# Eight tables looked up by matmul in place of seven, and the operand of the pair products laid out by field, in a DLRM tower on one core

## The chip, the cores and the metric

The kernel runs on one core of a Trainium2 chip. The time is device microseconds of one execution; a kernel's time is the median of its runs. The profile is of one further execution, and its own time is given beside its span.

## What is computed

For 512 samples there are 27 vectors of 128 float32 values each: a dense one, and one row out of each of 26 tables, chosen by the sample's ids. The tables have 1000, 1250, 12500 or 125000 rows. All 351 products of two different fields of a sample go, with the dense vector, into a network of three layers (512, 256 and 1 wide):

```python
combined = concatenate([dense[:, None, :], embeddings], axis=1)   # 512 x 27 x 128
interactions = einsum('bfd,bgd->bfg', combined, combined)
z = concatenate([dense, interactions[:, iu, ju], dense], axis=1)  # upper triangle, 607 columns
h = maximum(z @ W1 + b1, 0)
h = maximum(h @ W2 + b2, 0)
y = h @ W3
```

## The kernel before, in words

**Fields.** Seven tables of 1000 rows (ONEHOT, line 20) are not gathered: they are loaded whole, and their rows are found by a matmul with a one-hot matrix. The other 19 fields (GROUPS, line 33: six groups of 3, 4, 4, 4, 2 and 2) are gathered by POOL, one indirect DMA of 128 rows for each field and tile (line 270). There are four tiles of 128 samples. `rows` has two buffers, so a gather of tile 2 or 3 waits until the same group of two tiles ago was transposed.

**The look-up stage** (loops from lines 416, 541 and 654). For each table, PE spreads the ids over partitions (lines 333 and 336), DVE compares them with the row numbers (line 658: two instructions, of three blocks of 125 rows each), ACT makes the last two blocks (lines 503 and 508) and rounds the table to a `high` part (line 485, `copy`), DVE makes the `low` part in four pieces (line 666), and PE accumulates high and low parts times the one-hot matrix (line 346: two times eight matmuls of 512 columns). ACT copies the result, one field of all 512 samples, into CT (`rows_found`). The loop also transposes the gathered groups of tile 0 (FIRST_GROUPS, line 38) and copies them out of PSUM into CT, some by ACT and some by DVE (BY_ACT, line 40).

**CT** (line 99) is the operand of the products: [128 partitions, 512 samples, 32 places for fields], so the 27 values of one sample lie next to each other, and the samples of the four quadrants are interleaved. A copy that writes one field (or a group) for many samples puts its elements 128 B or more apart. Five of the 32 places are zeroed (`pad`, line 643).

**Products** (`product_set`, line 359). For each sample PE loads its 32 columns as weights and multiplies them with its 27 columns (line 366); the four quadrants of PSUM's partitions take turns. The profile has two records of each kind for a sample, 256 a tile. A tile has two sets of 64 samples, each in its own bank of PSUM. ACT copies 14 of the 27 columns of a set to MG (`base_columns`), DVE puts in 13 others under a mask (`merge`, line 616).

**The move.** Layer 1 needs the merged products as Z, with pairs on other partitions. For tiles 0 and 1 (BY_DMA, line 42), SP issues 16 DMAs a tile (line 243). For tiles 2 and 3, ACT and DVE make 8 copies each for each set (`move_merged`, line 285).

**The layers.** Layer 1 has for each of four blocks of 128 outputs a dense matmul (line 371) and four with pairs (line 381), layer 2 has eight (line 394), layer 3 two (line 402).

**Order.** Each engine's order is written out by hand, and the engines meet by semaphores. PE, from line 439 on, in words: products(0), all transposes of tile 1, products(1), a group of tile 2, layer1(0), a group, layers 2 and 3 of tile 0, a group, layer1(1), a group, layers 2 and 3 of tile 1, the last groups of tile 2, products(2), two groups of tile 3, layer1(2), the other groups, products(3), layers 2 and 3 of tile 2, and tile 3's three layers. Transposes alternate between two PSUM tiles pT, so the third waits until the first is copied out.

Of the kernel before, what the change touches and what calls it, by code (L numbers as in the profile page):

```python
# [9 lines left out]
P = 128  # L10
# [9 lines left out]
ONEHOT = [1, 13, 18, 20, 23, 24, 26]  # L20
NOH = len(ONEHOT)
PT = 125
ROWS = {1: 1000, 13: 1000, 18: 1000, 20: 1000, 23: 1000, 24: 1000, 26: 1000}
# [9 lines left out]
GROUPS = [[2, 3, 4], [5, 6, 7, 8], [9, 10, 11, 12], [14, 15, 16, 17], [19, 21], [22, 25]]  # L33
# [43 lines left out]
def dlrm_tower(nc, dense, ids, ids_by_table, tables, w1, b1, w2, b2, w3, out):  # L77
# [3 lines left out]
    with ctx:  # L81
# [17 lines left out]
        CT = sb("CT", [DIM, BATCH, PAD])  # L99
# [7 lines left out]
        w1s = sb("w1s", [P, HID1])  # L107
# [29 lines left out]
        last_blocks = [pS[:, 0, 0:P], pT[0][:, 0, :], pS[:, 1, 0:P], pT[1][:, 0, :]]  # L137
# [44 lines left out]
        z_in = [sem(f"z_in{t}") for t in range(BY_DMA)]  # L182
# [17 lines left out]
        def _(sp):  # L200
# [36 lines left out]
            sp.wait_ge(z_zero, 2)  # L237
            for t in range(BY_DMA):
                sp.wait_ge(merged, SETS * (t + 1))
                for s in range(QUADS):  # L240
                    for j in range(QUADS):
                        n = min(KZ, BLOCKS - KZ * j)
                        sp.dma_start(Z[t % 2][PAD * j:PAD * (j + 1), s, 0:n, :],  # L243
                                     MG[t % 2][PAD * s:PAD * (s + 1), KZ * j:KZ * j + n, :]).then_inc(z_in[t], 16)
# [50 lines left out]
        def all_columns(f):  # L295
            return CT[:, :, f:f + 1].rearrange("p (t q s) f -> p t s (q f)", t=TILES, s=QUADS)

        def by_quadrant(row):
            return row.rearrange("p (t s q) -> p t s q", t=TILES, s=QUADS)

        def evacuate_group(copy, t, i, done):
            fields = GROUPS[i]
            step = fields[1] - fields[0]
            columns = CT[:, t * P:(t + 1) * P, fields[0]:fields[-1] + 1:step].rearrange("p (q s) f -> p f s q", s=QUADS)
            copy(columns, pT[i % 2][:, 0:len(fields), :].rearrange("p f (s q) -> p f s q", s=QUADS)).then_inc(done, 1)

        @block.tensor
        def _(pe):
# [50 lines left out]
            def product_set(t, r):  # L359
# [14 lines left out]
            def layer1_pairs(t, m):  # L374
                if t < BY_DMA:
                    pe.wait_ge(z_in[t], 16 * QUADS * QUADS)
                else:
                    pe.wait_ge(z_dve, SETS * (t - BY_DMA + 1))
                    pe.wait_ge(z_act, SETS * (t - BY_DMA + 1))
# [6 lines left out]
            def layer2(t):  # L386
# [3 lines left out]
                for k0, ready in ((0, h1_dve), (2, h1_act)):  # L390
                    pe.wait_ge(ready, t + 1)
                    for m in range(M2):
                        for k in (k0, k0 + 1):
                            last = nc.tensor.matmul(pH[m][:, 2, :], w2_sb[:, k, m * P:(m + 1) * P], h1[t % 2][:, k, :],  # L394
                                                    start=(k == 0), stop=(k == M1 - 1))
# [3 lines left out]
            def layer3(t):  # L399
                for k, ready in enumerate((h2_dve, h2_act)):  # L400
                    pe.wait_ge(ready, t + 1)
                    last = nc.tensor.matmul(pY, w3_sb[:, k:k + 1], h2[:, k, :], start=(k == 0), stop=(k == M2 - 1))  # L402
# [50 lines left out]
            layer3(0)  # L453
            transposes(2, 2)
            layer1(1)
# [3 lines left out]
            for g in range(4, NG):  # L459
                transposes(2, g)  # L460
# [4 lines left out]
            for g in range(2, NG):  # L465
                transposes(3, g)
            products(3)
            layer2(2)
            layer3(2)

            t = TILES - 1

            pe.wait_ge(merged, SETS * t)
            for m in range(M1):
                layer1_dense(t, m)
            for m in range(M1):
                layer1_pairs(t, m)
            pe.wait_ge(y_ready, t)
# [4 lines left out]
        def _(act):  # L483
# [27 lines left out]
            def base_columns(t, r):  # L511
                act.wait_ge(gram, SETS * t + r + 1)
                if t >= BY_DMA:

                    act.wait_ge(z_in[t - BY_DMA], 16 * QUADS * QUADS)
                copy(merged_columns(t, r, BLOCKS), gram_bank(t, r)[:, SHIFT:FIELDS, :]).then_inc(copied, 1)

            def move(t, r):
                act.wait_ge(merged, SETS * t + r + 1)

                act.wait_ge(h1_ps, 2 * (t - 1))
                move_merged(copy, BY_ENGINE[0], t, r, z_act)
# [9 lines left out]
            def hidden2(t):  # L532
                act.wait_ge(h2_ps, M2 * (t + 1))
                nc.scalar.activation(h2[:, 1, :], pH[1][:, 2, :], ACT.Relu, bias=b2_sb[:, 1:2]).then_inc(h2_act, 1)
# [6 lines left out]
            for i in range(NOH):  # L541
# [12 lines left out]
                if i == 1:  # L554
                    act.wait_ge(xT_ready, 1)
                    copy(all_columns(0), by_quadrant(xT[:, :])).then_inc(x_field, 1)
# [14 lines left out]
            groups(1, range(NG))  # L571
            base_columns(1, 0)
            base_columns(1, 1)
            groups(2, (0,))
            hidden1(0)
            groups(2, (1,))
            hidden2(0)
            groups(2, (2,))
            hidden1(1)
            groups(2, (3,))  # L580
# [166 lines left out]
```

## Time and profile before

| what | us |
|---|---|
| median of three runs | 125.8 (125.27 to 127.47) |
| the profiled execution | 124.36 |
| its span | 122.6 |
| outside the span (difference) | 1.76 |
| mean granted clock of TensorE in it | 0.916 |

A line such as L366 is line 366 of the kernel. PE is TensorE's matmuls and PEld its weight loads, DVE is VectorE, ACT ScalarE, POOL GpSimd, SP the engine that issues most DMAs. "Busy" leaves out issuing, branches and semaphores. "<-issue" is an idle time that no semaphore in the profile explains. PEclk 1.00 is TensorE's full clock, 2.4 GHz, 0.50 the lower one of 1.2 GHz; values between are means over a stretch with both.

### The profile page before, as it was taken

How to read it: one execution, taken by the hardware profiler on the slowest of the kernel's cores; microseconds unless marked ns; L12 is line 12 of the kernel's file. 1: busy time of each engine (PE TensorE's matmuls, PEld its weight loads, DVE VectorE, ACT ScalarE, POOL GpSimd, SP SyncE). 2: the span in 40 equal slices, each digit the busy share in tenths (PEclk: the TensorE clock that was granted, in tenths of full speed). 3: DMA queues.
4: the chain of work that ended last, by engine and by line, in shares of the span. 5: the costliest groups of instructions: out<-in, count | busy, mean ns of one | idle time of the engine just before them, and what ended most of it. 6: DMA issues, size and time to landing. Idle time of an engine off the chain costs nothing.

```text
span 122.6 us, 3516 instructions
## 1 busy us (share of the span) xinstructions
PE 96.2 (78%) x1480; PEld 78.1 (64%) x1480; DVE 62.3 (51%) x121; ACT 57.5 (47%) x104; POOL 74.3 (61%) x87
## 2 busy tenths in 40 slices
PE   4959999999999876439669877996343985699793
PEld 4637677686688565318659737875333984596790
DVE  5889999999999801610171050112168133155211
ACT  4497999799899221620110510232179024166121
POOL 4678787777877877878787777778787840000000
PEclk9999999999999999955579999999997699559999
DMA  3999999785494221323222331212121210000000
GB/s 56 232 237 223 215 201 178 197 224 140 121 319 96 64 71 48 79 65 85 70 70 67 78 78 46 64 43 68 44 70 43 70 43 0 5 5 0 0 0 1
DMA packets 8571, 11.39 MB, mean 93 GB/s; under 512 B 4096, under 2 KB 5888, under 8 KB 8544
## 3 DMA queue, kind: packets, MB, share of 16 engines
q1 hardware_dynamic: 6124, 6.19, 21.6%
q0 software_dynamic: 2432, 4.99, 15.6%
q8 instruction: 11, 0.18, 0.6%
q14 instruction: 4, 0.03, 0.1%
HBM read 10.70 MB, written 0.00 MB: 87 GB/s over the span
## 4 chain that ended last, share of the span: by engine, by line
PE 31%; POOL 30%; issue 16%; SPq 8%; ACT 6%; DMA 5%; DVE 3%; POOLq 0%
POOL rows L270 30%; PE pS L366 10%; PE pS L381 9%; SPq L243 8%; PE pS L394 6%; ACT Z L485 3%; PE pT L324 2%; DMA rows<-in_tbl_dram,ids_sb 2%; DMA ids_sb<-in_ids_dram 2%; ACT CT L485 2%; PE pT L381 1%; DMA Z<-MG 1%; PE pS L371 1%; DVE Z L603 1%; PE pS L402 1%
## 5 line engine op out<-in xcount | busy, mean ns | idle before, releaser
L270 POOL DMA_INDIRECT rows<-in_tbl_dram,ids_sb x76 | 73.0, 961 | 24.3 <-issue 22.2
L658 DVE TENSOR_TENSOR onehot<-row_f,pS 125x1536 fp32r<-125x1536 f32 x14 | 23.9, 1746 | 0.6 <-PE pS L333 0.6
L366 PE MATMUL pS<-CT 128*32 128x27 f32 x1024 | 15.4, 212 | 9.2 <-issue 5.2
L381 PE MATMUL pS<-Z,w1z 128*128 128x128 f32 x112 | 16.5, 294 | 7.1 <-ACT Z L485 3.7
L366 PEld LDWEIGHTS pS<-CT 128*32 128x32 f32 x1024 | 13.5, 128 | 12.0 <-issue 9.9
L381 PEld LDWEIGHTS pS<-Z,w1z 128*128 128x128 f32 x112 | 14.9, 207 | 7.9 <-DVE Z L607 3.8
L346 PE MATMUL pS<-onehot,high 125*128 125x512 f32 x56 | 16.0, 432 | 0.4 <-ACT high L485 0.4
L616 DVE COPY_PREDICATED MG<-mask,pS 128x208 f32<-128x208 int32 x8 | 3.0, 381 | 25.9 <-ACT MG L485 23.1
L324 PE MATMUL pT<-ident,rows 128*128 128x128 f32 x76 | 12.5, 291 | 3.9 <-DVE CT L603 2.5
L346 PE MATMUL pS<-onehot,low 125*128 125x512 f32 x56 | 14.0, 393 | 0.0
L485 ACT COPY CT<-pT 128x512 f32<-128x512 f32 (+1 forms) x12 | 11.1, 926 | 5.8 <-PE pT L324 5.8
L346 PEld LDWEIGHTS pS<-onehot,high 125*128 125x128 f32 x56 | 11.0, 208 | 3.3 <-ACT high L485 0.8
L324 PEld LDWEIGHTS pT<-ident,rows 128*128 128x128 f32 x76 | 8.5, 145 | 7.2 <-issue 4.2
L529 ACT ACTIVATE h<-pS,b_sb 128x128 f32<-128x128 f32 x7 | 2.2, 364 | 23.0 <-PE pS L381 18.8
L485 ACT COPY MG<-pS 128x224 f32<-128x224 f32 x8 | 2.8, 345 | 21.0 <-PE pS L366 21.0
L603 DVE COPY CT<-pT 128x384 f32<-128x384 f32 (+2 forms) x12 | 10.0, 833 | 4.7 <-PE pT L324 4.6
L346 PEld LDWEIGHTS pS<-onehot,low 125*128 125x128 f32 x56 | 10.4, 188 | 2.4 <-DVE low L666 0.2
L666 DVE TENSOR_TENSOR low<-tab,high 125x256 fp32r<-125x256 f32 x28 | 10.0, 417 | 0.4 <-ACT high L485 0.4
L394 PE MATMUL pS<-h,w_sb 128*128 128x128 f32 x64 | 9.4, 307 | 0.8 <-ACT h L529 0.8
L394 PEld LDWEIGHTS pS<-h,w_sb 128*128 128x128 f32 x64 | 8.7, 218 | 1.3 <-issue 0.8
L503 ACT ACTIVATE away<-pS,row_f 125x512 f32<-125x512 f32 x14 | 8.8, 682 | 1.5 <-PE pS L336 1.5
L485 ACT COPY CT<-pS 128x512 f32<-128x512 f32 x7 | 7.5, 1073 | 3.4 <-PE pS L346 2.8
(47 smaller groups left out, 83.6 us busy)
## 6 DMA issues: line engine op xcount, KB each, us to landing
tab<-in_tbl_dram SPq DMA_DIRECT2D x7, 480.0 KB
rows<-in_tbl_dram,ids_sb POOLq DMA_INDIRECT x76, 2.8
w1x<-in_W_top_dram SPq DMA_DIRECT2D x2, 256.0 KB, 6.2
w_sb<-in_W_top_dram SPq DMA_DIRECT2D x1, 512.0 KB, 10.6
Z<-MG SPq DMA_DIRECT2D x24, 16.0 KB
w1z<-in_W_top_dram SPq DMA_DIRECT2D x14, 26.0 KB
dense_sb<-in_r_dense_output_dram SPq DMA_DIRECT2D x1, 256.0 KB, 4.6
w1z<-in_W_top_dram SPq DMA_DIRECT2D x16, 4.0 KB
```

The source lines that it names most:

```text
L243: sp.dma_start(Z[t % 2][PAD * j:PAD * (j + 1), s, 0:n, :], MG[t % 2][PAD * s:PAD * (s + 1), KZ * j:KZ * j + n, :]).then_inc(z_in[t], 16)
L270: pool.indirect_dma_start(out=rows[t % 2][:, PLACE[f], :], out_offset=None, in_=tables[f - 1][:, :], in_offset=bass.IndirectOffsetOnAxis(a ...
L324: last = nc.tensor.transpose(pT[i % 2][:, n, :], rows[t % 2][:, PLACE[f], :], ident[:, :])
L346: last = nc.tensor.matmul(pF[i % 2], part[:, i % 2, k * DIM:(k + 1) * DIM], onehot[:, i % 2, k, :], start=(part is high and k == 0), stop= ...
L366: last = nc.tensor.matmul(gram_bank(t, r)[PAD * s:PAD * (s + 1), :, q], sample, sample[:, 0:FIELDS], start=True, stop=True)
L381: last = nc.tensor.matmul(layer1_block(t, m), w1z[:, k, m * P:(m + 1) * P], Z[t % 2][:, :, k, :], start=False, stop=(k == KZ - 1))
L394: last = nc.tensor.matmul(pH[m][:, 2, :], w2_sb[:, k, m * P:(m + 1) * P], h1[t % 2][:, k, :], start=(k == 0), stop=(k == M1 - 1))
L485: return nc.scalar.copy(dst, src)
L503: last = nc.scalar.activation(away[:, a, :], pJ[i % 2][0:PT, :], ACT.Abs, bias=rows_of(i)[:, k:k + 1], scale=-1.0)
L603: return nc.vector.tensor_copy(dst, src)
L658: nc.vector.tensor_tensor(onehot[:, i % 2, ks, :], rows_of(i)[:, ks, None].to_broadcast(shape), pI[i % 2][0:PT, None, :].to_broadcast(shap ...
L666: last = nc.vector.tensor_tensor(low[:, i % 2, cols], tab[:, i % TABS, cols], high[:, i % 2, cols].bitcast(fp32), ALU.subtract)
```

## The change

A table of 1250 rows (field 21) joins the seven, so its matmuls have ten blocks of 125 rows in place of eight: its one-hot work on DVE is three and five blocks, its low part has pieces of 320 elements. There are 18 gathered fields in five groups (3, 4, 4, 4, 3). CT becomes [128 partitions, 32 fields, 512 samples]: a copy into it writes runs of 128 or 512 samples, and line 366's operands, the columns of one sample, lie 2 KB apart. Tiles 0 and 1 are moved by ACT and DVE, and tiles 0 to 2 with both sets in one copy of up to 128 elements a partition (8 copies an engine and tile); tile 3 still goes set by set. `pad(2)` and `pad(3)` go ahead of merge(1, 0) on DVE. PE's order is new: layer1(0) right after products(1), layers 2 and 3 of tile 2 ahead of products(3), and the dense matmuls of tile 3's layer 1 ahead of products(3), into other banks. `w1s` now shares memory with `w1x`.

```diff
-ONEHOT = [1, 13, 18, 20, 23, 24, 26]
+ONEHOT = [1, 13, 18, 21, 20, 23, 24, 26]
-GROUPS = [[2, 3, 4], [5, 6, 7, 8], [9, 10, 11, 12], [14, 15, 16, 17], [19, 21], [22, 25]]
+GROUPS = [[2, 3, 4], [5, 6, 7, 8], [9, 10, 11, 12], [14, 15, 16, 17], [19, 22, 25]]
-FIRST_GROUPS = {2: (0,), 3: (1,), 4: (2,), 5: (3,), 6: (4, 5)}
-BY_ACT = (False, True, False, True, False, True)
-BY_DMA = 2
+FIRST_GROUPS = {2: (0,), 3: (1,), 4: (2,), 5: (3,), 6: (4,)}
+BY_ACT = (False, True, False, True, False)
...
-        CT = sb("CT", [DIM, BATCH, PAD])
+        CT = sb("CT", [DIM, PAD, BATCH])
...
-        last_blocks = [pS[:, 0, 0:P], pT[0][:, 0, :], pS[:, 1, 0:P], pT[1][:, 0, :]]
+        last_blocks = [pS[:, i, 0:P] for i in (0, 4, 1, 5)]
...
-            sp.wait_ge(z_zero, 2)
-            for t in range(BY_DMA):
-                sp.wait_ge(merged, SETS * (t + 1))
-                for s in range(QUADS):
-                    for j in range(QUADS):
...
-        def move_merged(copy, quadrants, t, r, done):
-            q0 = r * PER_SET
+        def move_merged(copy, quadrants, t, samples, done):
             for s in quadrants:
                 for j in range(QUADS):
                     n = min(KZ, BLOCKS - KZ * j)
-                    dst = Z[t % 2][PAD * j:PAD * j + FIELDS, s, 0:n, q0:q0 + PER_SET]
-                    last = copy(dst, MG[t % 2][of_quadrant(s), KZ * j:KZ * j + n, q0:q0 + PER_SET])
+                    dst = Z[t % 2][PAD * j:PAD * j + FIELDS, s, 0:n, samples]
+                    last = copy(dst, MG[t % 2][of_quadrant(s), KZ * j:KZ * j + n, samples])
...
-            columns = CT[:, t * P:(t + 1) * P, fields[0]:fields[-1] + 1:step].rearrange("p (q s) f -> p f s q", s=QUADS)
-            copy(columns, pT[i % 2][:, 0:len(fields), :].rearrange("p f (s q) -> p f s q", s=QUADS)).then_inc(done, 1)
+            columns = CT[:, fields[0]:fields[-1] + 1:step, t * P:(t + 1) * P]
+            copy(columns, pT[i % 2][:, 0:len(fields), :]).then_inc(done, 1)
...
-                        sample = CT[:, t * P + QUADS * (r * PER_SET + q) + s, :]
+                        sample = CT[:, :, t * P + PQ * s + r * PER_SET + q]
                         last = nc.tensor.matmul(gram_bank(t, r)[PAD * s:PAD * (s + 1), :, q], sample, sample[:, 0:FIELDS],
...
-                copy(all_columns(f), by_quadrant(pF[i % 2])).then_inc(found_ready, 1)
+                copy(CT[:, f, :], pF[i % 2]).then_inc(found_ready, 1)
```

PE's order behind the look-up stage:

```diff
             products(1)
-            transposes(2, 0)
             layer1(0)
+            transposes(2, 0)
             transposes(2, 1)
             layer2(0)
             layer3(0)
+            layer1(1)
             transposes(2, 2)
-            layer1(1)
             transposes(2, 3)
             layer2(1)
             layer3(1)
-            for g in range(4, NG):
-                transposes(2, g)
+            transposes(2, 4)
             products(2)
             transposes(3, 0)
             transposes(3, 1)
             layer1(2)
-            for g in range(2, NG):
-                transposes(3, g)
-            products(3)
+            transposes(3, 2)
             layer2(2)
+            transposes(3, 3)
             layer3(2)
+            transposes(3, 4)
             t = TILES - 1
             pe.wait_ge(merged, SETS * t)
+            pe.wait_ge(y_ready, t)
             for m in range(M1):
                 layer1_dense(t, m)
+            products(t)
             for m in range(M1):
                 layer1_pairs(t, m)
-            pe.wait_ge(y_ready, t)
             layer2(t)
             layer3(t)
```

ACT's and DVE's orders follow it: base_columns or merge of a tile, then its move, with `move(0, 0, 1)` behind the groups of tile 1 and `move(1, 0, 1)` behind the merge of tile 1.

## Rows read from the trace of the kernel before

**Rows 1.** The page's busy time of each engine.
```profile
PE 96.2 (78%) x1480; PEld 78.1 (64%) x1480; DVE 62.3 (51%) x121; ACT 57.5 (47%) x104; POOL 74.3 (61%) x87
```
**Rows 2.** The chain that ended last: start us, us, what.
```profile
3.73 1.11 POOL rows L270
...
50.00 0.94 POOL rows L270
...
51.25 2.50 DMA rows<-in_tbl_dram,ids_sb
...
72.58 1.72 DMA Z<-MG
```
**Rows 3.** The timeline of the look-up stage's end: start us, us, instruction, idle before.
```profile
35.38 3.41 DVE L658 TENSOR_TENSOR onehot<-row_f,pS 125x1536 fp32r<-125x1536 f32 x2
...
38.71 1.42 DVE L666 TENSOR_TENSOR low<-tab,high 125x256 fp32r<-125x256 f32 x4
...
40.23 2.07 PE L346 MATMUL pS<-onehot,low 125*128 125x512 f32 x8
...
42.33 1.01 ACT L485 COPY CT<-pS 128x512 f32<-128x512 f32 x1 [2.20 <-PE pS L346]
```
**Rows 4.** Groups of instructions by line and form: busy us, mean ns, idle before.
```profile
L270 POOL DMA_INDIRECT rows<-in_tbl_dram,ids_sb x76 | 73.0, 961 | 24.3 <-issue 22.2 <-DMA ids_sb<-in_ids_dram 1.4 <-PE pT L324 0.6
...
L658 DVE TENSOR_TENSOR onehot<-row_f,pS 125x1536 fp32r<-125x1536 f32 x14 | 23.9, 1746 | 0.6 <-PE pS L333 0.6
...
L366 PE MATMUL pS<-CT 128*32 128x27 f32 x1024 | 15.4, 212 | 9.2 <-issue 5.2
...
L666 DVE TENSOR_TENSOR low<-tab,high 125x256 fp32r<-125x256 f32 x28 | 10.0, 417 | 0.4 <-ACT high L485 0.4
...
L485 ACT COPY CT<-pT 128x512 f32<-128x512 f32 x8 | 8.6, 1075 | 1.9 <-PE pT L324 1.9
...
L603 DVE COPY CT<-pT 128x512 f32<-128x512 f32 x4 | 4.2, 1061 | 3.2 <-PE pT L324 3.2
...
L603 DVE COPY CT<-pT 128x384 f32<-128x384 f32 x4 | 3.3, 828 | 0.2 <-PE pT L324 0.2
...
L485 ACT COPY MG<-pS 128x224 f32<-128x224 f32 x8 | 2.8, 345 | 21.0 <-PE pS L366 21.0
...
L485 ACT COPY Z<-MG 27x64 f32<-27x64 f32 x24 | 5.8, 241 | 0.3
...
L680 DVE TENSOR_TENSOR w1s<-w1x 128x512 f32<-128x512 f32 x1 | 0.7, 675 | 0.0
...
L485 ACT COPY xT<-pT 128x512 f32<-128x512 f32 x1 | 0.6, 577 | 0.0
```
**Rows 5.** Windows, line 366: stretch, length, PE and PEld busy (count), PEclk, DMA share, GB/s.
```profile
43.40:48.34 4.94, 3.57 (x256) 2.94 (x256) 1.00 0.24 61
55.25:61.24 5.99, 5.03 (x256) 4.46 (x256) 0.50 0.32 79
83.99:89.18 5.19, 3.24 (x256) 2.70 (x256) 1.00 0.23 62
103.35:108.22 4.87, 3.57 (x256) 3.32 (x256) 0.56 0.01 3
...
84.00:85.00 1.00, 1.00 (x104) 0.96 (x105) 1.00 0.23 66
```
**Rows 6.** The timeline behind the look-up stage: start us, us, instruction.
```profile
74.35 1.16 PE L381 MATMUL pS<-Z,w1z 128*128 128x128 f32 x8 [1.65 <-DMA Z<-MG]
...
79.57 2.05 PE L394 MATMUL pS<-h,w_sb 128*128 128x128 f32 x16 [0.28 <-ACT h L529]
...
82.39 0.66 PE L324 MATMUL pT<-ident,rows 128*128 128x128 f32 x4
...
93.97 2.05 PE L381 MATMUL pS<-Z,w1z 128*128 128x128 f32 x8 [3.66 <-ACT Z L485]
...
114.09 1.16 PE L381 MATMUL pS<-Z,w1z 128*128 128x128 f32 x8 [0.75 <-DVE Z L603]
```

More of the change, by code:

```diff
@@ L393, in layer2 @@
                         for k in (k0, k0 + 1):
-                            last = nc.tensor.matmul(pH[m][:, 2, :], w2_sb[:, k, m * P:(m + 1) * P], h1[t % 2][:, k, :],
+                            last = nc.tensor.matmul(layer2_block(t, m), w2_sb[:, k, m * P:(m + 1) * P], h1[t % 2][:, k, :],
                                                     start=(k == 0), stop=(k == M1 - 1))
@@ L401, in layer3 @@
                     pe.wait_ge(ready, t + 1)
-                    last = nc.tensor.matmul(pY, w3_sb[:, k:k + 1], h2[:, k, :], start=(k == 0), stop=(k == M2 - 1))
+                    last = nc.tensor.matmul(layer3_row(t), w3_sb[:, k:k + 1], h2[:, k, :], start=(k == 0), stop=(k == M2 - 1))
                 last.then_inc(y_ps, 1)
@@ L512, in base_columns, with move @@
                 act.wait_ge(gram, SETS * t + r + 1)
-                if t >= BY_DMA:
-                    act.wait_ge(z_in[t - BY_DMA], 16 * QUADS * QUADS)
+                if t >= 2:
+                    act.wait_ge(z_dve, moves_done(t - 2))
                 copy(merged_columns(t, r, BLOCKS), gram_bank(t, r)[:, SHIFT:FIELDS, :]).then_inc(copied, 1)
[L518 to L522, printed above, removed]
+            def move(t, first, last):
+                act.wait_ge(merged, SETS * t + last + 1)
+                if t >= 2:
+                    act.wait_ge(h1_ps, 2 * (t - 1))
+                move_merged(copy, BY_ENGINE[0], t, slice(first * PER_SET, (last + 1) * PER_SET), z_act)
             def hidden1(t):
@@ L571, in _ @@
             groups(1, range(NG))
+            act.wait_ge(z_zero, 2)
+            move(0, 0, 1)
             base_columns(1, 0)
             base_columns(1, 1)
-            groups(2, (0,))
+            move(1, 0, 1)
             hidden1(0)
-            groups(2, (1,))
+            groups(2, (0, 1))
             hidden2(0)
-            groups(2, (2,))
             hidden1(1)
-            groups(2, (3,))
+            groups(2, (2, 3))
             hidden2(1)
-            groups(2, range(4, NG))
-            act.wait_ge(z_zero, 2)
+            groups(2, (4,))
             base_columns(2, 0)
             base_columns(2, 1)
-            move(2, 0)
-            move(2, 1)
+            move(2, 0, 1)
             groups(3, (0, 1))
             hidden1(2)
-            groups(3, range(2, NG))
-            base_columns(3, 0)
-            base_columns(3, 1)
-            move(3, 0)
+            groups(3, (2,))
             hidden2(2)
-            t = TILES - 1
-            move(t, 1)
-            hidden1(t)
-            hidden2(t)
+            groups(3, (3, 4))
+            for r in range(SETS):
+                base_columns(3, r)
+                move(3, r, r)
+            hidden1(3)
+            hidden2(3)
         @block.vector
@@ L616, in merge, with move @@
                 nc.vector.copy_predicated(merged_columns(t, r, SHIFT), keep, gram_bank(t, r)[:, 0:SHIFT, :]).then_inc(merged, 1)
-            def move(t, r):
-                dve.wait_ge(merged, SETS * t + r + 1)
-                dve.wait_ge(h1_ps, 2 * (t - 1))
-                move_merged(copy if t == TILES - 1 else copy_one_port, BY_ENGINE[1], t, r, z_dve)
+            def move(t, first, last):
+                dve.wait_ge(merged, SETS * t + last + 1)
+                if t >= 2:
+                    dve.wait_ge(h1_ps, 2 * (t - 1))
+                move_merged(copy if t == TILES - 1 else copy_one_port, BY_ENGINE[1], t,
+                            slice(first * PER_SET, (last + 1) * PER_SET), z_dve)
             def hidden1(t):
@@ L690, in _ @@
             groups(1, range(NG))
+            move(0, 0, 1)
+            pad(2)
+            pad(3)
             merge(1, 0)
             merge(1, 1)
-            pad(2)
-            pad(3)
-            groups(2, (0,))
+            move(1, 0, 1)
             hidden1(0)
-            groups(2, (1,))
+            groups(2, (0, 1))
             hidden2(0)
             result(0)
-            groups(2, (2,))
             hidden1(1)
-            groups(2, (3,))
+            groups(2, (2, 3))
             hidden2(1)
             result(1)
-            groups(2, range(4, NG))
+            groups(2, (4,))
             merge(2, 0)
             merge(2, 1)
-            move(2, 0)
-            move(2, 1)
+            move(2, 0, 1)
             groups(3, (0, 1))
             hidden1(2)
-            groups(3, range(2, NG))
-            merge(3, 0)
-            merge(3, 1)
-            move(3, 0)
+            groups(3, (2,))
             hidden2(2)
+            groups(3, (3,))
             result(2)
-            move(3, 1)
-            t = TILES - 1
-            hidden1(t)
-            hidden2(t)
-            result(t)
+            groups(3, (4,))
+            for r in range(SETS):
+                merge(3, r)
+                move(3, r, r)
+            hidden1(3)
+            hidden2(3)
+            result(3)
 _INS = (["r_dense_output", "ids", "ids_by_table"] + [f"tbl_{i}" for i in range(TABLES)]
```

35 lines of the change are left out of this document (15 added, 20 removed).

## Prediction

> **What bounds the kernel now.** I read the page's head first. Over the whole span no engine is saturated: PE 78%, POOL 61%, DVE 51% [rows 1], so the kernel has stages, and I went on to the chain that ended last, in order of time [rows 2]. It runs down POOL's gathers from 3.73 us to 50.00 us, crosses to PE when the last gather of tile 1 has landed (51.25 us, then 2.50 us of DMA), and from there it stays near PE: products, the move of the merged products by DMA (1.72 us of landing at 72.58), layers, products again. So the first 53 us belong to POOL by the chain, the rest to PE's queue and to what it waits for.
>
> The timeline of the look-up stage [rows 3] shows a second bound beside POOL. DVE's blocks lie end to end: one-hot 35.38, low part 38.71, done at 40.13; PE's low matmuls of that table start at 40.23, its result is copied by ACT at 42.33 to 43.34, and products(0) starts at 43.40. This stage ends 10 us before POOL delivers tile 1, so today it has slack. POOL's own length is 76 gathers [rows 4] at 1.25 us start to start, the last of them 46 us after products(0) began.
>
> After products(0), PE works in stages whose lengths I take from the windows over line 366 [rows 5] and from the timeline [rows 6]: one tile of products 4.94, 5.99, 5.19 and 4.87 us, layer 1 some 4.5 us (four blocks 1.12 us apart at the full clock; 74.35 to 78.9), layers 2 and 3 2.9 us (79.57 to about 82.4), and from the start of the last pairs (114.09) to the end of the span 8.5 us.
>
> **The change, part by part.** *Fewer gathers.* 18 fields a tile in place of 19: 4 x 1.25 = 5.0 us less on POOL. The last gather starts at 98.67 now (the end of 76); it would start near 93.6 and, with the 2.50 us of DMA seen at 51.25 [rows 2], be there at 96.1.
>
> *One more table looked up, with 1250 rows.* DVE sets the pace. A table of eight blocks costs 3.33 us (35.38 to 38.71) plus 1.34 us of low part (1.42 alone, 0.08 of it beside the next). Ten blocks add two thirds of an instruction of 1746 ns (1.14 us), and four low parts that are a quarter longer (4 x 0.07 = 0.3 us). DVE now has the group of three fields ahead of the last table: +0.56. Its two earlier groups shrink by 0.27 and 0.37 (next part). Sum 4.67 + 1.14 + 0.3 + 0.56 - 0.64 = +6.0 us. ACT's last copy loses 0.43. So products(0) starts near 49.0 in place of 43.40. The ten us of slack behind it are used up in part: the stage after it no longer waits for gathers (tile 1 lands at about 51.2).
>
> *Writers write runs.* A copy out of PSUM with every element 128 B or more from the last takes ACT 1075 ns for 512 elements; the same form with a contiguous result (xT) takes 577 ns. DVE's go from 828 to 1061 ns for 384 and 512 elements, 1.8 ns an element; its contiguous pass over 512 takes 675 [rows 4]. So I take 0.58 us (ACT) and 0.69 us (DVE) for four fields, 0.56 us for three. In the look-up stage that is counted above. In the later tiles it shortens each evacuation that PE waits for: five groups of tile 1 then take about 3.75 us from products(0) to products(1).
>
> *TensorE reads at 2 KB distance.* Each of 512 samples is two weight loads of 32 and two matmuls of 27 columns by records, 1024 in all. Now a pair of records (load, matmul) passes every 15 ns of a tile's running time and every 19 ns in all, stalls for "issue" included, which make 5.2 us in the four tiles [rows 4]; the fastest stretch has 104 in 1.00 us, 9.6 ns [rows 5]. No row shows TensorE reading one element per 2 KB. Nothing excludes a cost; a gain I exclude, since the count of elements is the same. Lower end: ACT reads PSUM at 108 B distance for MG, 224 elements in 345 ns, 0.7 ns an element above its fixed time, no slower than its contiguous 512 in 577: a reader that pays nothing. Upper end: the writers' price, 1.75 ns an element (ACT, 1075 ns), which for 32 weights is 56 ns a record pair: 256 x 56 = 14.3 us a tile against 4.94, some +37 us in the kernel. I take the lower end: the nearest row is that of a read, four quadrants' matmuls are in flight together (27 columns in 9.6 ns is more than one stream delivers: the one-hot matmuls of 512 columns come at least 0.24 us apart), and the stall for issue covers a first slowing. The upper end stays in the range.
>
> The trace has the writers' side of this: 577 against 1075 ns [rows 4]. The Trainium skill, page "SBUF — State Buffer", section "SBUF: two separate sides", says that SBUF has 16-byte lines and that each access which crosses to a new line pays. The writers' rows agree with it. By that rule TensorE's reads, 27 or 32 lines where there were 7 or 8, would slow too, and the sum would be that of the third or fourth case below and not mine.
>
> *The moves of tiles 0 and 1* go from 32 DMAs on SP to ACT and DVE. Eight copies of up to 128 elements each: ACT takes 241 ns for 64 and 345 for 224 elements, so 0.30, in all 2.3 us. For tile 0 this lies beside products(1) on PE, for tile 1 beside layer 1 of tile 0; both are free. What goes is PE's wait for the DMA at 74.35; SP has nothing behind these DMAs but the output's. If that cover went, each would cost 2.3 us. For tile 2 one pass of 2.3 us takes the place of 16 copies, 3.9 us, and PE does wait for it (3.66 us at 93.97 [rows 6]): -1.6 us.
>
> *The tail.* layer2(2), layer3(2) and the dense matmuls go ahead of products(3). Between products(3) and the last pairs there were 5.9 us; now there is the merge (0.9) and a move of 1.96 us, 3.0 in all.
>
> **The sum, as a walk along PE.** products(0) 49.0, +5.0 = 54.0; tile 1's groups +3.75 = 57.75; products(1) +5.0 = 62.75 (warm now, since PE no longer starves before it; it ran at 0.50 of the clock [rows 5]); layer1(0) +4.5 = 67.25; two groups +0.95; layers 2, 3 and y +3.25 = 71.45; layer1(1) +4.5; two groups +0.95 = 76.9; layers 2, 3 +2.9; last group and its copy +1.3 = 81.1, where before had 83.99. products(2) +5.0 = 86.1; merge 1.1 and move 2.3 = 89.6; layer1(2) 4.5 and 0.7 for a clock that falls in the wait (it cost 1.4 in before) = 94.8; groups, layers 2 and 3 to 98.9 (the last gather is there at 96.1, so POOL is no longer late); dense to 99.9, products(3) to 104.9; merge 0.9 and move 2.0, 107.9; then 8.5 and 0.7 for the clock: span 117.1 us against 122.6. The profiled execution took 124.36, 1.76 more than its span: 118.9. The median shown, 125.8, is 1.44 above the profiled execution, and the new kernel is measured the same way: **120.3 us**.
>
> **The rivals.** *Second case, TensorE's reads slow by half.* The pair passes in 22.7 ns: 5.8 us a tile, the stall shrinks to 0.5: +1.3 us in each of four tiles, all on PE's path since the walk has no slack after 49.0: +5.3, 125.6. For it: line fetches must rise fourfold. Against: the reads are spread over four quadrants.
>
> *Third case, the other side of nothing.* The place is line 366, the mechanism a read per element: the one-hot matmuls stream at most one element per 0.47 to 0.5 ns; slowed by the writers' factor (1.75 over 0.78, 2.2) that is 1.1 ns, 30 ns for 27. 256 x 30 = 7.7 us, no stall left: +2.7 a tile, +10.8: 131. It decides from the point where a tile costs over 1.9 us more than now (25 ns a pair with some stall left), when the 5.5 us of gain are gone and 2% on top is near. *Fourth case:* the full writers' price, 56 ns: 120 + 37 = 157.
>
> *Fifth case: the look-up stage or the clock takes more than I count*, with the reads free. If PE, which is nearly as full as DVE there, adds its own 20 matmuls of the long table behind DVE, and layer 1 and the tail run at the lower clock, that is 3 to 4 us: 124. The stretch at 0.50 and 0.56 in before speaks for it [rows 5]; the lack of any further PE idle against.
>
> **How the numbers follow.** Forecast 0.42, second case 0.20, third 0.23, fourth 0.10, fifth 0.05. The likeliest gives 120.3 us (its own range 116.5 to 123.5). The range 116.5 to 142 holds all but most of the fourth case and the edges. A difference under 2% (123.3 to 128.3 us) is about what a measurement here cannot tell from none. Faster: the forecast and part of the fifth, 0.44. Within 2%: most of the second, part of the fifth, 0.19. Slower: third, fourth and the edge of the second, 0.37.
>
> **What would show it.** In the profile after: 512-element copies to CT near 0.58 and 0.69 us; products(0) starting at 49; last gather starting near 93.6; 72 gathers; no wait of PE for a DMA into Z; and, above all, a tile of products in 5.0 us with a matmul of line 366 still near 210 ns. If a tile takes 6.3, 7.7 or 14 us, the second, third or fourth case is right and the step on the reads is what failed. If the reads are free and the time is still above 123, the walk's clock or look-up term is wrong.

## The result, and the profile after

The changed kernel takes 134.47 us (median of four runs, 132.48 to 134.94) against 125.56 of before: 1.064 of it, 95% interval 1.044 to 1.083. Some executions of a kernel take over 1.5% more than its fastest, so ratios and their intervals leave these out, while medians count all. Forecast were 120.3 us and faster. The third case of the prediction (131 us, a tile of products in 7.7 us) is the one that came, on the side it named, with the mechanism in another shape.

The page after, with busy times, the granted clock in 40 slices, and the queue that brings instructions:

```profile
PE 116.1 (87%) x1498; PEld 98.3 (74%) x1498; DVE 76.0 (57%) x136; ACT 60.0 (45%) x113; POOL 73.5 (55%) x84
...
PEclk9999999999999999999599999999995999996589
...
q8 instruction: 12, 0.20, 0.6%
```

Groups by line and form, answering to [rows 4]. Line 359 is what was line 366, line 267 what was 270:

```profile
L267 POOL DMA_INDIRECT rows<-in_tbl_dram,ids_sb x72 | 72.1, 1002 | 22.8 <-issue 21.3 <-DMA ids_sb<-in_ids_dram 1.2 <-PE pT L317 0.3
...
L359 PE MATMUL pS<-CT 128*32 128x27 f32 x1024 | 29.3, 283 | 2.7 <-DVE CT L592 1.6 <-ACT CT L475 0.7 <-issue 0.4
...
L475 ACT COPY CT<-pT 128x512 f32<-128x512 f32 x8 | 4.7, 586 | 3.3 <-PE pT L317 3.1
...
L592 DVE COPY CT<-pT 128x384 f32<-128x384 f32 x8 | 4.4, 555 | 1.6 <-PE pT L317 1.6
...
L592 DVE COPY CT<-pT 128x512 f32<-128x512 f32 x4 | 2.8, 688 | 5.2 <-PE pT L317 5.2
```

The writers did what was forecast: 586 ns (forecast 580) for four fields on ACT, 688 (690) and 555 (560) on DVE, where before had 1075, 1061 and 828. There are 72 gathers. And the matmuls of the products have gone from 15.4 us of busy time to 29.3, while the "issue" idle before them, 5.2 us in [rows 4], is down to 0.4 by the page. The windows over that line, one a tile, answer to [rows 5]:

```profile
51.15:58.37 7.22, 7.21 (x256) 7.10 (x256) 1.00 0.21 55
62.56:69.73 7.17, 7.17 (x256) 7.05 (x256) 0.76 0.19 50
88.26:96.33 8.07, 7.58 (x256) 7.26 (x256) 1.00 0.21 53
111.00:118.31 7.31, 7.31 (x256) 7.20 (x256) 1.00 0.02 4
```

A tile takes 7.2 to 8.1 us, where 5.0 was forecast; a pair of records passes every 28 ns, in the tile at 0.76 of the clock as in those at 1.00. A second thing is in the timeline, beside PE's products of tiles 1 and 3 and behind them:

```profile
61.51 5.36 ACT L475 COPY Z<-MG 27x128 f32<-27x128 f32 x8
...
62.33 7.45 DVE L596 TENSOR_TENSOR Z<-MG 27x128 f32<-27x128 f32 x8
...
71.98 2.33 ACT L475 COPY Z<-MG 27x128 f32<-27x128 f32 x8 [1.86 <-DVE MG L605]
...
71.99 2.25 DVE L596 TENSOR_TENSOR Z<-MG 27x128 f32<-27x128 f32 x8
...
115.63 3.56 ACT L475 COPY Z<-MG 27x64 f32<-27x64 f32 x8 [0.44 <-DVE MG L605]
...
122.10 6.42 PE L371 MATMUL pS<-Z,w1z 128*128 128x128 f32 x32 [3.79 <-ACT Z L475]
```

The same eight copies to Z take ACT 5.36 and DVE 7.45 us beside products(1), and 2.33 and 2.25 us when PE is at layer 1 (71.98). Beside products(3) ACT needs 3.56 us for eight small ones, 1.96 before. In the last line shown, PE has waited 3.79 us and takes 6.42 for the last 32 records of layer 1, which needed 3.85 in the kernel before (114.09 to 117.94; the first records are in [rows 6]).

### The profile page after: what moved, and what is told of

It reads as the page before. It is cut to its first block, busy times and chain, and to the rows that moved or that the text cites. A ratio compares the mean times of both kernels' runs of the same rounds, so it can differ in the third digit from the quotient of the medians.

```text
span 133.1 us, 3551 instructions
## 1 busy us (share of the span) xinstructions
PE 116.1 (87%) x1498; PEld 98.3 (74%) x1498; DVE 76.0 (57%) x136; ACT 60.0 (45%) x113; POOL 73.5 (55%) x84
## 4 chain that ended last, share of the span: by engine, by line
PE 78%; ACT 11%; DVE 3%; DMA 3%; issue 2%; SPq 0%; ACTq 0%
PE pS L339 25%; PE pS L359 19%; PE pS L371 14%; ACT Z L475 6%; PE pT L317 5%; PE pS L384 5%; PE pS L364 3%; DMA idt<-in_ids_by_table_dram 3%; PE pS L326 2%; DVE CT L592 2%; PE pT L384 1%; PE pS L329 1%; DVE MG L605 1%; ACT MG L475 1%; PE pS L392 1%
## 5 line engine op out<-in xcount | busy, mean ns | idle before, releaser
L359 PE MATMUL pS<-CT 128*32 128x27 f32 x1024 | 29.3, 283 | 2.7 <-DVE CT L592 1.6
L359 PEld LDWEIGHTS pS<-CT 128*32 128x32 f32 x1024 | 28.7, 234 | 3.9 <-issue 2.7
L649 DVE TENSOR_TENSOR onehot<-row_f,pS 125x1536 fp32r<-125x1536 f32 (+1 forms) x16 | 28.4, 1813 | 2.2 <-PE pS L326 2.2
L371 PE MATMUL pS<-Z,w1z 128*128 128x128 f32 x128 | 20.5, 319 | 6.0 <-ACT Z L475 6.0
L371 PEld LDWEIGHTS pS<-Z,w1z 128*128 128x128 f32 x128 | 19.2, 234 | 6.2 <-DVE Z L592 3.9
L475 ACT COPY Z<-MG 27x128 f32<-27x128 f32 (+2 forms) x40 | 15.1, 378 | 3.6 <-DVE MG L605 3.2
L475 ACT COPY MG<-pS 128x224 f32<-128x224 f32 x8 | 2.8, 345 | 24.4 <-PE pS L359 24.3
L657 DVE TENSOR_TENSOR low<-tab,high 125x256 fp32r<-125x256 f32 (+1 forms) x32 | 11.7, 427 | 0.4 <-ACT high L475 0.4
L596 DVE TENSOR_TENSOR Z<-MG 27x128 f32<-27x128 f32 (+1 forms) x24 | 11.6, 485 | 0.4
L592 DVE COPY CT<-pT 128x384 f32<-128x384 f32 (+1 forms) x12 | 7.2, 599 | 6.8 <-PE pT L317 6.8
L475 ACT COPY CT<-pS 128x512 f32<-128x512 f32 x8 | 4.7, 585 | 10.4 <-PE pS L339 10.4
L475 ACT CAST high<-tab 125x1024 fp32r<-125x1024 f32 (+1 forms) x8 | 8.6, 1074 | 0.0
```

The lines of the kernel that those rows point to most:

```text
L359: last = nc.tensor.matmul(gram_bank(t, r)[PAD * s:PAD * (s + 1), :, q], sample, sample[:, 0:FIELDS], start=True, stop=True)
L371: last = nc.tensor.matmul(layer1_block(t, m), w1z[:, k, m * P:(m + 1) * P], Z[t % 2][:, :, k, :], start=False, stop=(k == KZ - 1))
L475: return nc.scalar.copy(dst, src)
L592: return nc.vector.tensor_copy(dst, src)
L596: return nc.vector.tensor_tensor(dst, src, src, ALU.max)
L649: nc.vector.tensor_tensor(onehot[:, i % 2, ks, :], rows_of(i)[:, ks, None].to_broadcast(shape), pI[i % 2][0:PT, None, :].to_broadcast(shap ...
```

## The experiments

All are compared with the kernel before on the same chip. The time of before moves by 2 to 7 us among its executions on one chip, so small differences are read from the profile's rows, and a ratio is given with its interval where there is one.

### Which part of the change costs: layout or form

**CT by sample again**, in the changed kernel:

```diff
-        CT = sb("CT", [DIM, PAD, BATCH])
+        CT = sb("CT", [DIM, BATCH, PAD])[:, :, :].rearrange("p b f -> p f b")
```

> The changed kernel with one thing put back: CT is stored by sample, then field (the 32 fields of a sample in a run of 128 B, copies into CT write at a distance again). Theory R (TensorE pays for each read at a distance): a tile of products goes back from 7.2 to about 5.0 us, copies into CT back to 1075 and 1061 ns for 512 elements; 4 x 2.3 less for products, 0.9 less for tile 3's first moves, some 2.8 more for the writers: 126.7 us. Rival F (the form with eight tables or the new order of the work is what costs, not the layout): above 131 us, products beside 7 us or the loss elsewhere.

131.35 us, ratio 1.037 (1.013 to 1.061). Its group of the products (count, busy us, mean ns, idle before):

```profile
L359 PE MATMUL pS<-CT 128*32 128x27 f32 x1024 | 14.1, 203 | 13.8 <-issue 10.2
```

Theory R is half right. The matmuls' busy time halves, 29.3 to 14.1 us, but stalls for issue grow from 0.4 to 10.2 us, and the sum falls only from 29.7 to 24.3. Against R's 126.7 some 5 us are missing; the layout of the reads doesn't explain them. R had reckoned with 5.0 us a tile, so 4.3 of them are in the products, as stalls. This run has the layout of before and the rest of the change, and its ratio lies above 1: the form costs too.

**CT by field, in the kernel before** (order and seven tables kept; the sample index made natural, as in the changed kernel):

```diff
-        CT = sb("CT", [DIM, BATCH, PAD])
+        CT = sb("CT", [DIM, PAD, BATCH])
...
-                        sample = CT[:, t * P + QUADS * (r * PER_SET + q) + s, :]
+                        sample = CT[:, :, t * P + PQ * s + r * PER_SET + q]
```

> The kernel before with one thing changed: CT laid out by field, then sample. Theory R: a tile of products takes 7.2 us; of tile 0 a part hides in the wait for tile 1's gathers, the other three pay 2.2 each, evacuations give back about 1: 131 us. Rival F: 125 us or less, since the writers get faster and nothing else changes.

130.72 us median, beside 128.87 for before; the runs spread too much for an interval. The row has the same 29 us as the changed kernel:

```profile
L366 PE MATMUL pS<-CT 128*32 128x27 f32 x1024 | 28.9, 281 | 2.6 <-ACT CT L485 2.6
```

So the layout alone brings the cost of the reads, and with it alone the time is above before: F's "125 or less" is out.

### What sets the cost of a read

**2064 B in place of 2048**, in the changed kernel:

```diff
-        CT = sb("CT", [DIM, PAD, BATCH])
+        CT = sb("CT", [DIM, PAD, BATCH + 4])[:, :, 0:BATCH]
```

> The changed kernel with four unused elements behind each field's 512 samples, so that the columns of a sample lie 2064 B apart in place of 2048. Theory R (each element is a read of its own, whatever the distance): 7.2 us a tile, 134.5 us within 1. Rival B (2048 B is a distance at which the reads of one sample meet in the same part of the memory): a tile near 5 us, 124 to 126 us.

128.79 us, beside 128.87 of before; run once more as the measure of the last experiments, 128.15 us and a ratio of 1.005 (0.992 to 1.018). The products:

```profile
L359 PE MATMUL pS<-CT 128*32 128x27 f32 x1024 | 18.4, 228 | 8.4 <-issue 6.2
```

18 ns a pair in place of 28. Theory R as it stood, a price for each element whatever the distance, is out. B is right that 2048 B is a bad distance, and wrong in that 2064 is free or brings the time to 125. The copies to Z beside products(1) are back to their usual time, so they were slowed by PE's reads and not by each other:

```profile
59.55 2.34 ACT L475 COPY Z<-MG 27x128 f32<-27x128 f32 x8
...
60.38 2.23 DVE L596 TENSOR_TENSOR Z<-MG 27x128 f32<-27x128 f32 x8
```

Then the distance was made small, with both operands read from one row (other numbers, same instructions). At a step of 8 B:

```diff
-                        sample = CT[:, :, t * P + PQ * s + r * PER_SET + q]
-                        last = nc.tensor.matmul(..., sample, sample[:, 0:FIELDS],
+                        flat = CT[:, 0:2, :].rearrange("p f b -> p (f b)")
+                        at = (t * P + PQ * s + r * PER_SET + q) % 16
+                        weights = flat[:, at:at + 63:2]
+                        moving = flat[:, at:at + 53:2]
+                        last = nc.tensor.matmul(..., weights, moving,
```

> The changed kernel with both operands of the products taken from the dense field's row of CT at a step of 8 B, 32 and 27 elements in a stretch of 256 B (so the products computed are not the reference's; count and shapes of all instructions stay). Theory R with lines of 16 B of which two elements are used: a pair of records 15 to 19 ns, a tile 5.0 us, some 125 us. Rival S (any step but one element costs the same): 28 ns, 7.2 us a tile, 134 us. Under half a price, 21 ns, 5.5 to 6 us a tile.

129.6 us in its one execution, and

```profile
L363 PE MATMUL pS<-CT 128*32 128x27 f32 x1024 | 13.9, 202 | 12.2 <-issue 9.7
```

The matmuls alone are at 13.6 ns a pair, as in runs: a step of 8 B is free, and S is out. The time did not follow, for the stalls came back (9.7 us).

At 16 B, the same edit with `:4`:

> The changed kernel with both operands of the products read at a step of 16 B from the dense field's row (products of other numbers). If a line of 16 B is what counts (one element of each line): 18 ns a pair or more, as at 2064 B. If only large powers of two are bad: 14 ns as at 8 B.

126.5 us in its one execution:

```profile
L363 PE MATMUL pS<-CT 128*32 128x27 f32 x1024 | 18.3, 227 | 7.7 <-issue 5.4
```

18 ns, the same as at 2064 B. And at 128 B, with `:32`, over two rows:

> The same at a step of 128 B, over the rows of the first two fields. If the cost comes from steps of a large power of two, growing with it: between 18 and 28 ns. If 2048 B alone is bad: 18 ns as at 2064 B. Copies to Z beside products(1): slow only where the pair takes over 20 ns.

134.43 us in its one execution, the time of the changed kernel:

```profile
L363 PE MATMUL pS<-CT 128*32 128x27 f32 x1024 | 29.5, 279 | 2.3 <-DVE CT L596 1.6
```

128 B is as bad as 2048 B (29.5 against 29.3 us), so the cost doesn't grow with the power of two beyond it, and the expectation "between" is missed. Beside products(1) the copies to Z are slow here too, though less than at 2048 B. And here the copies out of PSUM to MG are slow as well, 578 ns in the mean where every other kernel shown has 345:

```profile
61.56 3.58 ACT L479 COPY Z<-MG 27x128 f32<-27x128 f32 x8
...
62.38 3.98 DVE L600 TENSOR_TENSOR Z<-MG 27x128 f32<-27x128 f32 x8
...
L479 ACT COPY MG<-pS 128x224 f32<-128x224 f32 x8 | 4.6, 578 | 24.5 <-PE pS L363 24.5
```

The six distances by the mean pace, busy time over 1024:

| distance | ns a pair | busy us | idle "issue" us |
|---|---|---|---|
| 4 B (run) | 13.8 | 14.1 | 10.2 |
| 8 B | 13.6 | 13.9 | 9.7 |
| 16 B | 17.9 | 18.3 | 5.4 |
| 2064 B | 18.0 | 18.4 | 6.2 |
| 128 B | 28.8 | 29.5 | none shown |
| 2048 B | 28.6 | 29.3 | 0.4 |

Two steps are in it. One lies between 8 and 16 B, where two elements or only one come out of 16 B; the other has 128 B and 2048 B on one side, 16 and 2064 on the other. The Trainium skill, page "SBUF — State Buffer", section "SBUF: two separate sides", says that SBUF has lines of 16 B, and that at least two hits in a line are needed for full speed. The first step agrees with it. The second step stands on these rows alone. That it comes from parts of the memory that repeat every 128 B is an argument from the copies that get slow beside it, and is not shown: no distance of 32 or 64 B was run. The runs at 8, 16 and 128 B also read the same small stretch of CT for every sample, so distance and place change together in them; only 2048 against 2064 B is a change of the distance alone.

**Which operand.** In the changed kernel, at 2048 B, the weights were read in a run, and then the moving operand:

```diff
+                        weights = flat[:, at:at + 32:1]
+                        moving = sample[:, 0:FIELDS]
```

> The changed kernel with the products' weights (32 elements) read from a run of the dense field's row; the moving operand (27 elements) still at 2048 B. The products are those of other numbers. If the moving side alone is enough to pace it: 27/32 of 28 ns or more, 24 to 28 ns a pair. If the weights pace it: 14 to 18 ns, as at 8 B. If both reads go through the same place one after the other: about half, 14 to 16 ns beyond which the stall shows.

```profile
L363 PE MATMUL pS<-CT 128*32 128x27 f32 x1024 | 18.3, 250 | 8.1 <-issue 5.9
```

```diff
+                        weights = sample
+                        moving = flat[:, at:at + 27:1]
```

> The converse: weights at 2048 B, moving operand in a run of the dense field's row (products of other numbers). If the weights pace it: 28 ns a pair. If the moving side does: 14 to 18 ns. If both in one place: 14 to 16 ns, as in the run before it.

```profile
L363 PE MATMUL pS<-CT 128*32 128x27 f32 x1024 | 21.2, 234 | 5.5 <-issue 3.2
```

125.24 and 126.36 us in one execution each. The moving reads alone cost 17.9 ns a pair, the weights alone 20.7, neither 13.8, both 28.6. No expectation had this: neither operand paces it alone, and both together cost more than the sum of the two (4.1 + 6.9 = 11.0 ns, against 14.8). The copies to Z beside products(1) keep their time with either alone: ACT 2.40 us in both runs, DVE 2.28 and 2.25. The changed kernel itself, on the chip of these runs:

> The changed kernel itself once more, on the chip of the next three, as their measure. 7.2 us a tile, 28 ns a pair of records, copies to Z beside products(1) two to three times as long as beside layer 1; 134 us, or 4 to 7% above the kernel before on this chip.

133.33 us, ratio 1.052 (1.043 to 1.062), products 28.8 us busy.

### Why the form gains nothing where the reads are cheap

The sum of busy and issue time is 24.3, 23.6, 23.7 and 24.6 us for the four cheaper distances, whatever the matmuls take. That spoke for a supply of instructions that holds PE up. It is not the same floor in every program: the kernel before has 15.4 + 5.2 = 20.6 us with the same reads as the first of these. But in one program the stalls have fixed places. In all kernels of the changed form whose reads are cheap, at 4, 8, 16 and 2064 B, they come after the same count of pairs: 163 in products(0), 142 in products(1), 123 and 251 in products(2), 158 in products(3). The two of products(2) are 128 pairs apart, which is 256 records of loads and matmuls. **Products in bfloat16** have one record for each load and matmul and not two (the products are rounded in this kernel):

```diff
-        CT = sb("CT", [DIM, PAD, BATCH])
+        CT = sb("CT", [DIM, PAD, BATCH + 8], mybir.dt.bfloat16)[:, :, 0:BATCH]
```

> The changed kernel with CT in bfloat16 and 520 elements (1040 B) a field: the products are rounded, each matmul is one record and not two. Theory I (below some 18 ns a pair, the products are paced by the supply of TensorE's instructions: records and stalls together came to 24.3 to 24.6 us in three kernels whose records alone took 18.4, 14.1 and 13.9): half the records of line 359, so records and stalls together near 12 us, 4 fewer instruction packets of 16 KB. Rival: stalls stay near 6 to 10 us, because they come from something else than the count of instructions.

117.81 us in its one execution.

```profile
q8 instruction: 8, 0.13, 0.4%
...
L359 PE MATMUL pS<-CT 128*32 128x27 bf16 x512 | 9.2, 226 | 3.5 <-DVE CT L592 1.6
```

Eight packets of instructions in place of twelve, 9.2 us busy for half the records, and one stall of 1.21 us in all four tiles (ahead of part of products(2)): 10.4 us in place of 24.6. Theory I holds. The stall belongs to the count of instructions: twelve packets of 16 KB bring the 2,996 records of the changed kernel (two times 1,498 in the page's head), 250 each, and a PE that is through with them sooner only waits longer for the next. The one stall left comes after 123 pairs of products(2), as before; a tile has only 128 pairs now, so the old places after 142, 158, 163 and 251 pairs don't come up in it.

**The tail.** At 2064 B, the dense matmuls of tile 3 were put back behind products(3):

```diff
-            for m in range(M1):
-                layer1_dense(t, m)
             products(t)
+            for m in range(M1):
+                layer1_dense(t, m)
```

> The changed kernel at 2064 B, with one thing moved on PE: the four dense matmuls of tile 3's layer 1 stand behind products(3) again in place of ahead of it. Theory C (the last layer 1 is slow because TensorE's clock falls in the wait for the last move, which nothing fills): the wait shrinks from 2.9 to about 1.9 us, the last 32 records of layer 1 take 3.8 us and not 5.3 to 6.5; 1.5 to 3 us less than at 2064 B alone, some 126 us. Rival W (the wait is set by ACT's and DVE's copies and the clock does not depend on where 1 us of matmuls stands): no change within 0.5.

Ratio 1.007 (0.994 to 1.020), no gain; 2064 B alone was not run on this chip, and had 1.005 on another. The wait did shrink to 1.84 us, but

```profile
117.33 5.44 PE L371 MATMUL pS<-Z,w1z 128*128 128x128 f32 x32 [1.84 <-ACT Z L475]
```

the last 32 records still take 5.44 us. So 1 us of matmuls in that wait didn't keep the clock. The edit was too weak to tell whether the clock matters at all. **Filling the waits** does tell:

```diff
             transposes(3, 1)
+            for _ in range(6):
+                nc.tensor.matmul(pS[:, 2, 0:P], ident[:, :], ident[:, :], start=True, stop=True)
             layer1(2)
...
             products(t)
+            for _ in range(10):
+                nc.tensor.matmul(pT[1][:, 0, :], ident[:, :], ident[:, :], start=True, stop=True)
```

> The changed kernel at 2064 B once more, on the chip of the next three, as their measure: 1.00 to 1.02 of the kernel before, 127 to 129 us, products with their stalls 24 to 25 us.

> The changed kernel at 2064 B with unused matmuls of the identity in two waits of PE: six ahead of layer1(2), ten behind products(3). Theory C (the lower clock after these waits costs 1 to 2 us each): the granted clock stays at 1.00 through layer1(2) and the last layers, the last 32 records of layer 1 take 3.8 us, not 5.3; 2 to 3 us less than at 2064 B. Rival: the clock falls as before, or the fillers delay the pairs: no change or 1 us more.

124.36 us, 0.982 (0.972 to 0.992) of before, where the same kernel without fillers has 1.005 (0.992 to 1.018). The windows over layer 1's pairs, tile 2 and then tile 3, without the fillers:

```profile
93.60:101.30 7.70, 5.51 (x32) 5.14 (x32) 0.69 0.10 28
114.70:120.30 5.60, 5.44 (x32) 5.28 (x32) 0.70 0.01 3
```

and with them:

```profile
95.40:100.00 4.60, 4.14 (x32) 3.90 (x32) 1.00 0.07 18
113.70:117.70 4.00, 3.81 (x32) 3.65 (x32) 1.00 0.01 4
```

The granted clock goes from 0.69 and 0.70 to 1.00, and PE's work from 5.51 and 5.44 to 4.14 and 3.81 us: 3.0 us together. Some 0.8 us of it are lost again, since the pairs start later behind the fillers: 11.79 us after the start of products(2) in place of 11.28, and 8.47 after that of products(3) in place of 8.22. The medians differ by 3.8 us, which their noise allows. Theory C holds in this form, but the fall in a wait isn't certain. In the kernel with only its weights in a run, PE waited 2.95 us with nothing in the wait, and the next 32 records passed as at the full clock:

```profile
114.92 3.81 PE L375 MATMUL pS<-Z,w1z 128*128 128x128 f32 x32 [2.95 <-ACT Z L479]
```

The other kernels with such a wait of 2.9 us and no fillers took 5.44 to 6.53 us there, and both kernels with fillers (the second is shown further down) 3.81.

The fillers test the supply of instructions too. Twelve pairs of records more stand ahead of products(3), and its stall comes 12 pairs earlier, after 146 in place of 158. First without the fillers, then with them:

```profile
106.60 2.73 PE L359 MATMUL pS<-CT 128*32 128x27 f32 x158
110.12 1.77 PE L359 MATMUL pS<-CT 128*32 128x27 f32 x98 [0.80 <-issue]
...
105.34 2.58 PE L359 MATMUL pS<-CT 128*32 128x27 f32 x146
108.88 1.98 PE L359 MATMUL pS<-CT 128*32 128x27 f32 x110 [0.96 <-issue]
```

In the run on the tail, which takes 8 pairs away ahead of it, it comes after 166. So these stalls belong to places in PE's stream of instructions.

**Seven tables**, at 2064 B, with field 1 gathered:

```diff
-ONEHOT = [1, 13, 18, 21, 20, 23, 24, 26]
-GROUPS = [[2, 3, 4], [5, 6, 7, 8], [9, 10, 11, 12], [14, 15, 16, 17], [19, 22, 25]]
+ONEHOT = [13, 18, 21, 20, 23, 24, 26]
+GROUPS = [[1, 2, 3, 4], [5, 6, 7, 8], [9, 10, 11, 12], [14, 15, 16, 17], [19, 22, 25]]
```

> The changed kernel at 2064 B with seven tables looked up in place of eight: field 1 is gathered (groups of 4, 4, 4, 4, 3, so 76 gathers), the table of 1250 rows stays. Theory Q (from products(0) on, PE's queue is the bound, so what the eighth table adds ahead of it is paid in full until the gathers are late): products(0) starts 4.9 us earlier, near 46; tile 1's gathers land at 53.7 and take back 1 or 2; the last gather lands near 101, ahead of PE: 3 us less than at 2064 B. Rival G (POOL is still the bound, so fewer gathers pay): no less, or 2 to 5 us more.

126.33 us median (122.64 to 128.3), no interval. Its profiled execution took 122.64 us, that of eight tables on the same chip 126.68. products(0) starts at 44.52 us in place of 50.22 by the two timelines, and PE then waits 0.56, 0.88 and 1.25 us for gathers that it had never waited for with eight tables. This bears out Q in direction. But 1.1 of the 5.7 us between the two starts are not the table's: the ids for the look-up came earlier in this execution, so DVE's first one-hot work began at 5.05 us in place of 6.10. **Both at once:**

> Both at once. If Q and C both hold and are independent: 5 to 6 us less than at 2064 B, about 122 us, 0.96 of the kernel before.

121.83 us, 0.962 (0.951 to 0.973): this kernel beats before and after. Against the one with eight tables and fillers (0.982) it is the better measure of the table, for there DVE's first one-hot work begins at the same time, 5.14 and 5.11 us. Their profiled executions took 124.07 and 121.17 us, 2.9 apart, near Q's 3. With eight tables products(0) started at 49.66 us, with seven at 44.75:

```profile
49.66 2.83 PE L359 MATMUL pS<-CT 128*32 128x27 f32 x163 [0.67 <-ACT CT L479]
...
44.75 3.12 PE L359 MATMUL pS<-CT 128*32 128x27 f32 x181 [0.68 <-ACT CT L479]
```

That is 4.9 us earlier. Waits for gathers of 0.55 and 2.57 us take back a part. G, by which fewer gathers pay, is out.

**The kernel before with CT by field at 2064 B** is the layout's gain by itself:

> The kernel before with CT by field, then sample, and four unused elements behind each row of 512 samples (2064 B). Theory B (2048 B is the bad distance, 2064 B costs TensorE 18 ns a pair, which the stalls for issue cover in part): tiles of 5 to 5.5 us, writers at 0.58 and 0.69 us; the look-up stage gets shorter but hides behind POOL, evacuations give 1 to 2 us: 0.98 to 1.00 of the kernel before. Theory F (layout by field costs here at any distance): 1.02 or more.

```profile
L366 PE MATMUL pS<-CT 128*32 128x27 f32 x1024 | 19.6, 228 | 6.1 <-issue 3.3
```

126.95 us, 0.986 (0.978 to 0.995). Its tiles take 5.4 to 6.6 us by the timeline. The layout's net gain is small but real where TensorE's reads stay off the bad distance: 1.4%, between 0.5 and 2.2.

## Why the prediction was wrong, point by point

- *TensorE reads at 2 KB distance: "I take the lower end".* This is the step that failed. It took a reader of PSUM at 108 B (ACT) as the nearest row for a reader of SBUF, and let four quadrants in flight stand for room to spare. Measured: 28.6 ns a pair, between its ends of 15 and 56 ns. Four tiles took 29.8 us by the windows against the walk's 20.0: 9.8 of the 16 us between the walk's end and the profiled execution (134.94 against 118.9).
- *The third case* had 30 ns a pair, 7.7 us a tile and no stall, which is nearly what the windows show (7.2 to 8.1). Its mechanism, a price for every element whatever the distance, holds only in part: 16 B costs 18 ns, 128 and 2048 B cost 28 to 29. So its 30 ns came near by luck. It had a chance of 0.23 where the forecast had 0.42.
- *The products' term of 5.0 us* was too small even where the reads are cheap. It came from the kernel before, whose tiles have 15.4 + 5.2 us in all, and took the stalls as fixed. At 2064 B the same four stages take 24.6 us (5.72, 6.16, 7.44, 5.29). The page's row "issue" was read and its cause was not asked for: the stalls stand at places in PE's stream of instructions, and the new order puts five of them into the products where before has four.
- *The look-up stage.* products(0) started at 51.15, forecast 49.0. In before, the ids for the look-up were converted at 3.24 us, here at 4.62 us, and DVE's first one-hot work began 1.3 us later (4.96, 6.25); that is the larger part of the 2.1 us. The time of this conversion moves without a change of the code: 3.68 and 4.47 us in the two executions at 2064 B. The DVE terms were right: the one-hot work of ten blocks took 4.47 us (3.41 for eight), the low part 1.69.
- *"Both are free", of the moves beside products(1).* They took 5.4 and 7.5 us and not 2.3, since TensorE's reads slowed them. Here there was just room, since DVE ended tile 0's moves at 69.78 us and PE's pairs of tile 0 began at 69.98; in the tail the same effect held ACT for 3.56 us in place of 1.96, and the second set's base copy began some 0.9 us after products(3) were done (118.31, 119.21).
- *The tail* was given 0.7 us for the clock and took 2.5: the last 32 records 6.30 us busy at 0.56 of the clock (6.56 us when the kernel was run again, 3.85 in before). Between products(3) and the pairs there were 3.8 us, forecast 3.0. Taking layers 2 and 3 of tile 2 and the dense matmuls out of that gap took out what had kept TensorE busy in it.
- *Fewer gathers, writers, the DMA wait.* Right: 72 gathers, the last starting at 96.43 (forecast 93.6; some gathers took up to 1.87 us) and never waited for; no wait for a DMA into Z. But the gain of the gathers could not be had: with PE's queue as the bound, an eighth table ahead of products(0) costs more than half of what it adds (4.9 us), and seven tables were faster by 2.9 us in the profiled pair with fillers.
- *Two slips in its readings*, which move nothing in its sum: the last gather of before starts 55.3 us after products(0) began (98.67, 43.40), not 46, and a pair of records passes every 20.5 ns in the four windows together, not 19.

## What to carry to other kernels

Before an operand's layout is changed for its writers, work out what TensorE's reads come to at the new distance, and pad the row if the distance is one of those that were bad here, 128 or 2048 B: four unused elements took a pair from 28.6 to 18 ns. Other multiples of 128 B weren't run with these float32 operands. Where the profile gives TensorE idle time to "issue", count its instructions; shortening the matmuls there moves time from one column to the other, and only fewer instructions (10.4 us against 24.6) take it out. And a step taken out of a wait takes its cover with it, for the clock too: sixteen unused matmuls in two waits were worth 2% here.

## What was unexpected of the hardware

- Reading both operands at 2048 B costs more than the two costs together (17.9 ns with the moving one alone, 20.7 with the weights alone, 28.6 with both, 13.8 with neither), though loads and matmuls overlap in the profile.
- TensorE's reads at 2048 B slow copies of ACT and DVE from SBUF to SBUF by 2.3 and 3.3 times (5.36 against 2.33 us, 7.45 against 2.25), at 128 B by 1.5 and 1.8 times, and at 16 and 2064 B not at all, nor with only one operand at 2048 B. ACT's copies out of PSUM kept their 345 ns beside reads at 2048 B, but took 578 in the mean at 128 B. Why the two differ is open.
- Eight records of matmuls ahead of a wait of 1.84 us left a lower clock behind it (5.44 us for the next 32 records); 20 records ahead of a wait of 0.52 us left the full one (3.81). One empty wait of 2.95 us left the full one too, so what decides isn't shown.
- PE's stalls for "issue" stand at fixed counts of instructions, and move when unused ones are put ahead of them (12 pairs more, 12 pairs earlier).
